# Layer 0's mixture of experts: from dense experts to tiles of routed rows, scattered and gathered through DRAM

### What does this kernel compute?

```python
    def _L0_ffn_ref(hidden_states, Wr, br, Wg_s, bg_s, Wu_s, bu_s, Wd_s, bd_s, Wg, bg, Wu, bu, Wd, bd):
        H, I, E, K = (256, 128, 32, 8)
...
        logits = jnp.dot(x.astype(jnp.float32), Wr) + br
        aff = jax.nn.sigmoid(logits)
        top_v, top_i = jax.lax.top_k(aff, K)
        top_w = top_v / (jnp.sum(top_v, axis=-1, keepdims=True) + 1e-09)
...
        w_full = w_full.at[jnp.arange(T)[:, None], top_i].set(top_w)
        shared = jnp.dot(silu(jnp.dot(x, Wg_s) + bg_s) * (jnp.dot(x, Wu_s) + bu_s), Wd_s) + bd_s
        gate = silu(jnp.einsum('th,ehi->eti', x, Wg) + bg[:, None, :])
        up = jnp.einsum('th,ehi->eti', x, Wu) + bu[:, None, :]
        down = jnp.einsum('eti,eih->eth', gate * up, Wd) + bd[:, None, :]
        routed = jnp.einsum('te,eth->th', w_full, down)
        return (shared + routed).reshape(b, s, h)
...
    x = x + _L0_ffn_ref(_layernorm(x, axis=-1), L0_ffn_Wr, L0_ffn_br, ...)
```

### What does the change do?

Layer 0's feed-forward part takes the form of layer 2's. Each of the 8 choices of a token becomes a row. The 16 token tiles form three sections of 4, 8 and 4 tiles, with 63, 95 and 63 tiles of rows, the most that padding can need; all 221 are worked, whatever their filling. Routing of the three sections comes first, with VectorE finding each row's place; GpSimd issues 128 scatters (one for each token tile and choice), and 128 gathers that bring results back. For a tile TensorE turns the rows, starts the gate and up sums with a bias product (the biases split in three bf16 parts, picked by a one-hot column), and reads the weights at the address of the tile's owner, a register. All 33 experts' weights are loaded whole. The shared expert and the down biases (chosen shares times `bd`, padded to 128 rows) come as 16 units behind the tiles. The DRAM rows are zeroed during layer 0's attention, and layer 2 uses the first of these buffers in place of its own, without zeroing it again.

```diff
+            nc.vector.memset(k.zeros[:, :], 0.0)
...
+            @block.sync
+            def _(sp):
+                for rows in k.routed:
+                    tiles = rows.shape[0] // P
+                    sp.dma_start(rows.rearrange("(i p) d -> p i d", p=P), k.zeros[:, :].unsqueeze(1).broadcast_to([P, tiles, DIM])).then_inc(k.zeroed, 16)
...
+    SIZES = (4, 8, 4)
+    FIRST = (0, 4, 12)
+    CHUNKS = ((0,), (1, 2), (3,))
+    TILES = [t * TOP + E - 1 for t in SIZES]
+    BEGIN = [sum(TILES[:g]) for g in range(3)]
+    ALL = sum(TILES)
+    UNITS = BATCH + ALL
+    BATCHED = 24
...
+        JOBS = (("x", 0, 0), ("x", 0, 1), ("route", 0), ("rank", 0), ("shift", 0), ("own", 0), ("choose", 0),
+                ("x", 1, 0), ("x", 1, 1), ("x", 2, 0), ("x", 2, 1), ("route", 1),
+                ("rank", 1), ("shift", 1), ("own", 1), ("choose", 1), ("choose", 2), ("x", 3, 0), ("x", 3, 1), ("route", 2),
+                ("rank", 2), ("shift", 2), ("own", 2), ("choose", 3))
...
+        def gather_at(g, j):
+            return (BEGIN[1] + 6 + j * 3 // 4, BEGIN[2] + 6 + j * 3 // 4, ALL)[g]
+        COMBINED = {}
+        for g in range(2):
+            for t in range(FIRST[g], FIRST[g] + SIZES[g]):
+                at = gather_at(g, TOP * (t - FIRST[g]) + TOP - 1) + 4
+                if at + 2 < ALL:
+                    for c in range(TOP):
+                        COMBINED.setdefault(at + c // 3, []).append((t, c))
+        for t in range(FIRST[2], FIRST[2] + 2):
+            for c in range(TOP):
+                COMBINED.setdefault(ALL + 8 + 6 * (t - FIRST[2]) + c // 5, []).append((t, c))
+        LEFT = sorted(set(range(BATCH)) - {t for pieces in COMBINED.values() for t, _ in pieces})
+        names = ("loaded weighted split measured rooted normed step act_took dve_took made marked weighed padded indexed upped silued "
+                 "multiplied hidden_turned hidden_copied downed out_taken tile_turned tile_copied combined read0 read1 read2 read3")
+        with phase(k, "experts", names) as (block, s), ExitStack() as more:
...
+            @block.sync
+            def _(sp):
+                for dst, src in first:
+                    sp.dma_start(dst, src).then_inc(s["loaded"], 16)
+                for part in range(4):
+                    at = slice(8 * part, 8 * part + 8)
+                    sp.dma_start(experts[:, at, :], k.w[n + "experts"][:, at, :]).then_inc(s["weighted"], 16)
+                for m in range(ALL + 7):
+                    if m < ALL:
+                        g = group_of(m)
+                        if m == BEGIN[g]:
+                            sp.wait_ge(k.scattered[g], 16 * TOP * SIZES[g])
+                        if m >= 4:
+                            sp.wait_ge(s["tile_turned"], m - 3)
+                        sp.dma_start(tile_in[:, m % 4, :], rows_dram[g][sl(m - BEGIN[g]), :]).then_inc(s[f"read{m % 4}"], 16)
+                    if m >= 7:
+                        j = m - 7
+                        g = group_of(j)
+                        sp.wait_ge(s["out_taken"], j + 1)
+                        sp.dma_start(back_dram[g][sl(j - BEGIN[g]), :], tile_out[:, j % 4, :]).then_inc(s[f"wrote{j % 4}"], 16)
+
+            @block.gpsimd
+            def _(pool):
+                pool.wait_ge(k.zeroed, 16 * len(rows_dram))
+                for g in range(3):
+                    for chunk in CHUNKS[g]:
+                        pool.wait_ge(s["indexed"], chunk + 1)
+                        for t in range(GROUP * chunk, GROUP * chunk + GROUP):
+                            for c in range(TOP):
+                                nc.gpsimd.indirect_dma_start(rows_dram[g][:, :], bass.IndirectOffsetOnAxis(index[:, t, c:c + 1], 0),
+                                                             rows[:, t, :], None).then_inc(k.scattered[g], 16)
+                for g in range(3):
+                    pool.wait_ge(k.scattered[g], 16 * TOP * SIZES[g])
+                for g in range(3):
+                    for r in range(4):
+                        pool.wait_ge(s[f"wrote{r}"], 16 * len(range(r, BEGIN[g] + TILES[g], 4)))
+                    for t in range(FIRST[g], FIRST[g] + SIZES[g]):
+                        if t >= 2:
+                            pool.wait_ge(s["combined"], t - 1)
+                        for c in range(TOP):
+                            nc.gpsimd.indirect_dma_start(rows[:, TOP * (t % 2) + c, :], None, back_dram[g][:, :],
+                                                         bass.IndirectOffsetOnAxis(index[:, t, c:c + 1], 0)).then_inc(k.gathered[t % 2], 16)
+
+            @block.tensor
...
+                def turn(m):
+                    if m == 0:
+                        for job in (("choose", 3), ("own", 2)):
+                            job_taken(pe, job)
+                    if m % BATCHED == 0:
+                        count = min(BATCHED, ALL - m)
+                        _, values = nc.values_load_multi_w_load_instructions(
+                            owner[0:1, m:m + count], engines=[mybir.EngineType.PE], min_val=0, max_val=E - 1,
+                            skip_runtime_bounds_check_because="the owners are clamped to the last expert")
+                        expert_of.update({m + j: value for j, value in enumerate(values)})
+                    pe.wait_ge(s[f"read{m % 4}"], 16 * (m // 4 + 1))
+                    if m >= 2:
+                        pe.wait_ge(s["tile_copied"], m - 1)
+                    for kt in range(KD):
+                        last = nc.tensor.transpose(turned_bank(m)[:, sl(kt)], tile_in[:, m % 4, sl(kt)], k.ident[:, :])
+                    last.then_inc(s["tile_turned"], 1)
+                def up(u):
+                    if u >= 2:
+                        pe.wait_ge(s["multiplied"], u - 1)
+                    t = u - ALL
+                    if is_tile(u):
+                        if u == 0:
+                            pe.wait_ge(s["weighted"], 16 * 4)
+                        nc.tensor.matmul(gate_bank(u), one_hot[:, u:u + 1].broadcast_to([3 * E, P]), bias_parts[:, :], start=True, stop=False)
+                        pe.wait_ge(s["tile_copied"], u + 1)
+                    else:
+                        nc.tensor.matmul(gate_bank(u), k.ident[:, 0:1].broadcast_to([P, P]), shared_bias[:, :], start=True, stop=False)
+                    for kt in range(KD):
+                        x = tileT[:, u % 2, sl(kt)] if is_tile(u) else xT[t // GROUP][:, kt, sl(t % GROUP)]
+                        last = nc.tensor.matmul(gate_bank(u), x, weight(u, 2 * kt * INNER, 2 * INNER), start=False, stop=kt == KD - 1)
+                    last.then_inc(s["upped"], 1)
+                def turn_hidden(u):
+                    pe.wait_ge(s["multiplied"], u + 1)
+                    if u >= 2:
+                        pe.wait_ge(s["hidden_copied"], u - 1)
+                    nc.tensor.transpose(hidden_bank(u), hidden[:, u % 2, :], k.ident[:, :]).then_inc(s["hidden_turned"], 1)
+                def down(u):
+                    if u >= 2:
+                        pe.wait_ge(s["out_taken"], u - 1)
+                    if not is_tile(u):
+                        t = u - ALL
+                        nc.tensor.matmul(out_bank(u), chosenT[t // GROUP][:, sl(t % GROUP)], bd[:, :], start=True, stop=False)
+                    pe.wait_ge(s["hidden_copied"], u + 1)
+                    nc.tensor.matmul(out_bank(u), hiddenT[:, u % 2, :], weight(u, 2 * KD * INNER, DIM), start=is_tile(u), stop=True).then_inc(s["downed"], 1)
+                for job in JOBS:
+                    make(job)
+                for u in range(-3, UNITS):
+                    if is_tile(u + 3):
+                        turn(u + 3)
+                    if 0 <= u + 2 < UNITS:
+                        up(u + 2)
+                    if u >= 0:
+                        down(u)
+                    if 0 <= u + 1 < UNITS:
+                        turn_hidden(u + 1)
...
+                def copy(m):
+                    act.wait_ge(s["tile_turned"], m + 1)
+                    if m >= 2:
+                        act.wait_ge(s["upped"], m - 1)
+                    nc.scalar.activation(tileT[:, m % 2, :], turned_bank(m), ACT.Copy).then_inc(s["tile_copied"], 1)
+                def silu(u):
+                    act.wait_ge(s["upped"], u + 1)
+                    if u >= 2:
+                        act.wait_ge(s["multiplied"], u - 1)
+                    nc.scalar.activation(gate[:, u % 2, :], gate_bank(u)[:, 0:INNER], ACT.Silu).then_inc(s["silued"], 1)
...
+                def mark(g):
...
+                        v.match_replace(rest[:, j, :], top[:, j, :], affinity[:, j, :], -1.0)
+                    for j in range(T):
+                        last = v.max_index(which[:, j, :], top[:, j, :], affinity[:, j, :])
+                    link(last)
+                    v.tensor_scalar(mine[:, 0:E * T].rearrange("p (e t) -> p t e", e=E), rest[:, 0:T, :], 0.0, None, ALU.is_lt).then_inc(s["marked"], 1)
```

(174 more changed lines are left out.)

194 lines of the change are left out of this document (168 added, 26 removed).

### What does the profiler show before the change?

How to read it: one execution, slowest core, us unless ns; L and a number is a source line. 1 busy time by engine, 2 the same in 40 slices (tenths; PEclk the granted TensorE clock), 3 DMA queues, 4 the chain that set the end, 5 groups by cost and what they waited for, 6 DMA issues and landing times. The chain is left out here.

```text
span 4752.3 us, 51878 instructions
## 1 busy us (share of the span) xinstructions
PE 3819.2 (80%) x17970; PEld 2154.0 (45%) x17974; DVE 2464.4 (52%) x4742; ACT 1770.3 (37%) x3743; POOL 690.7 (15%) x828
## 2 busy tenths in 40 slices
PE   6778499999978879944557757794859999998968
PEld 3555355555546545532344444454522333332545
DVE  5645344444432326547465465454258888884531
ACT  5757111111121214312223233241127777775411
POOL 3435100000000002210031131221031111111200
PEclk9878599999987879977757757796979999999979
DMA  1000000000000010000100000002230000000000
GB/s 51 16 1 1 11 20 20 20 20 10 10 23 0 0 37 1 1 27 0 38 1 0 0 0 0 19 1 107 64 95 14 14 21 14 21 8 19 1 20 18
DMA packets 52040, 88.39 MB, mean 19 GB/s; under 512 B 10239, under 2 KB 40002, under 8 KB 49146
## 3 DMA queue, kind: packets, MB, share of 16 engines
q1 hardware_dynamic: 50298, 81.55, 5.3%
q0 software_dynamic: 1536, 4.20, 0.3%
HBM read 69.20 MB, written 16.52 MB: 18 GB/s over the span
## 5 line engine op out<-in xcount | busy, mean ns | idle before, releaser
L3114 DVE TENSOR_REDUCE peaks<-ps 128x1 f32<-128x1024 f32 x512 | 608.8, 1220 | 149.5 <-PE ps L3060 144.3
L3142 ACT ACTIVATE attn<-ps 128x512 f32<-128x512 f32 x1024 | 535.4, 602 | 118.4 <-PE ps L3051 116.8
L1574 PE MATMUL ps<-xA,experts 128*128 128x512 f32 x1056 | 481.5, 601 | 23.0 <-PEq L58 23.0
L3060 PE MATMUL ps<-keys,queries 96*128 96x512 bf16 x1024 | 396.8, 393 | 19.3 <-DMA keys<-parts 15.5
L3051 PE MATMUL ps<-queries,keys 99*128 99x512 bf16 x1024 | 390.5, 385 | 3.5 <-ACT attn L3142 2.7
L1587 ACT ACTIVATE silu_gate<-ps,experts 128x512 f32<-128x512 f32 x132 | 90.7, 687 | 585.3 <-PE ps L1574 585.3
L1574 PEld LDWEIGHTS ps<-xA,experts 128*128 128x128 f32 x1056 | 202.4, 193 | 233.0 <-issue 227.2
L1603 DVE SCALAR_TENSOR_TENSOR x<-ps,share_now,x 128x256 f32<-128x256 f32 x528 | 219.0, 477 | 118.8 <-PE ps L1564 118.1
L3073 PE MATMUL ps<-attn,head_values 128*32 128x512 f32 x2048 | 272.4, 604 | 0.0
L1564 PE MATMUL ps<-experts,hidden 128*128 128x256 f32 x1056 | 247.7, 379 | 0.0
L1612 DVE SCALAR_TENSOR_TENSOR hidden<-ps,experts,silu_gate 128x512 f32<-128x512 f32 x132 | 99.1, 751 | 270.2 <-PE ps L1574 270.2
(11 more groups left out here) (565 smaller groups left out, 6937.8 us busy)
## 6 DMA issues: line engine op xcount, KB each, us to landing
experts<-in_L_ffn_experts SPq DMA_DIRECT2D x11, 1155.0 KB
experts<-in_L_ffn_experts SPq DMA_DIRECT2D x8, 1024.0 KB, 15.3
parts<-parts SPq DMA_DIRECT2D x48, 128.0 KB, 1.9
queries<-parts SPq DMA_DIRECT2D x96, 64.0 KB, 2.2
keys<-parts SPq DMA_DIRECT2D x96, 64.0 KB, 2.2
routed_rows<-zeros SPq DMA_DIRECT2D x1, 2944.0 KB, 11.2
tile_in<-routed_rows SPq DMA_DIRECT2D x23, 128.0 KB, 2.1
expert_rows<-tile_out SPq DMA_DIRECT2D x23, 128.0 KB, 1.7
```

The lines of the kernel that those rows point to most:

```text
L1574: last = nc.tensor.matmul(k.ps[:, base + m % 2, :], now[:, e, at + kt * INNER:at + (kt + 1) * INNER], xA[:, kt, sl(c, GT)], start=kt == 0, ...
L3060: last = nc.tensor.matmul(k.ps[:, SB + p % PB, :], queries[h % 3][0:ROWS, sl(t)], keys[h % 3][0:ROWS, sl(c, CHUNK)], start=True, stop=True)
L3114: v.tensor_reduce(peaks[:, r % 2, i // 2, i % 2:i % 2 + 1], k.ps[:, at:at + 2, :], AX.XY, ALU.max).then_inc(s["maxed"], 1)
L3142: nc.scalar.activation(attn[:, n % RING, :], bank(("score", n)), ACT.Exp, scale=1.0 / 16.0).then_inc(s["read"], 1)
```

### How long did it take before?

| | |
|---|---|
| time, median of 3 runs (lowest to highest) | 4755.65 us (4735.47 to 4756.31) |
| the profiled execution's own time | 4754.31 us |
| its span in the trace | 4752.3 us |
| its mean granted TensorE clock | 0.854 |

### Faster or slower?

Faster: a run takes 5.5% less time than it did.

The changed kernel takes 4490.17 us, median of 4 runs (4472.12 to 4494.74), beside 4747.23 us before in the same runs: the ratio is 0.9453, 95% interval 0.9415 to 0.9491, 257 us less.

The account below looks back on a forecast made before the run. TensorE was taken as the bound: tiles 475 us, shared units 40, routing and scatters 85, gathers' tail 15, filling and loads 15, sum 630 against 780. The 150 us gain less 15 gave 4620 us, range 4555 to 4710.

Parts of the forecast that it names:

- TensorE's streaming sets the pace: Layer 0's expert stage: TensorE sets the time where the change acts; the dense loop's 710 us for 132 units goes.
- the price of a tile: Layer 0's expert tiles: 2.1 us of TensorE work each, taken as 221 x 2.15 = 475 us.
- the forecast's pieces: TensorE work in one tile: three f32 products 1.42 us, three transposes 0.5, a small bf16 product 0.15.
- filling and register loads: Layer 0's new expert loop: pipeline filling and register loads add 15 us.
- The routing before: Ahead of the old dense expert loop: estimated at 70 us, making 780 us for the old stage.
- The new routing: Ahead of the new tile loop: routing on VectorE and the first 32 scatters take 85 us.
- 45 us and then 32 scatters: Ahead of the tiles: about 45 us of norm, top-8 and ranking, then 41 us for 32 scatters.
- Gathers and adds outlast the shared units: Behind the last tile: 32 gathers (41 us) and adds end about 15 us after the shared units' 40 us.
- The zeroing under layer 0's attention: Zeroing more DRAM rows lies hidden under layer 0's attention; the sum gives it no time.
- Layer 2 didn't move: Layer 2, which reuses the first zeroed buffer: forecast to hardly move.
- The rival, 3.0 us a tile from hand-overs: Tiles' small steps don't hide behind two buffers: 188 us eats the gain, 4810 us; slower given 0.07.
- small waits: Whole stage: 15 us of the 150 us gain kept back for them.

### Why was the prediction right in its direction and wrong in its size?

The forecast was 4620 us, 4555 to 4710; the kernel takes 4490, a gain of 257 us where 135 was forecast. That TensorE's streaming sets the pace before and after was right; the price of a tile was not, and what stands ahead of the tiles is another chain than the forecast's.

**The main cause of the gain.** The stage was bound by TensorE before and is bound by it after, and TensorE streams less: 132 dense units of 5.16 us (681 us) became 221 tiles of 1.74 us (385 us) and 16 shared units. The experts' stretch fell from 715 to 467 us, which is 248 of the 267 us between the two profiled executions (257 by the medians). TensorE's granted clock was 0.98 to 1.00 in the dense loop and in the tiles, so the clock is no part of it. That streaming sets the pace was shown by doing the gate and up products of each tile twice: the tile grew by what the pass streams, from 1.74 to 2.60 us, and the kernel by 172 us.

**The step that failed: the price of a tile.** The forecast took 2.15 us for a tile from busy sums, a sum per line over the number of its instructions: 0.236 us for half of a 256-column f32 product, 0.15 to 0.20 for a transpose. Measured from start to start these are 0.216 and 0.11, and the tile 1.74. Of the 0.41 us too much, 0.12 lie in the three products, 0.17 in the three transposes, 0.04 in the bias product, and 0.08 are rounding up, as the forecast's pieces make 2.07. A busy sum counts the end of a matmul that runs under the start of the next, and where lines alternate each line counts it. Layer 2's tiles in the trace before already showed it: 4.84 us by busy sums, 4.12 from start to start, so the price could have been had. The dense loop, beside which the tiles were set, had been taken at its elapsed 710 us, so only the new side was priced too dear. The tiles were put at 475 us and filling and register loads at 15; together they took 409, so this term alone was 81 us too dear.

The Trainium skill says on the page "Perfetto Trace Analysis" (its opening note, and "Identifying the Most-Contended Engine") that matmul busy time is a bad metric of how close a kernel is to its peak, because matmuls are pipelined. The trace agrees that it misleads, with the 4.84 and 4.12 us of layer 2's tile, but not in the direction: that section says that pipelined instructions look smaller in the trace, and here the sum over lines came out larger than the time.

**What the tiles took beyond streaming.** 409 less 385 is 24 us. Every 24 tiles the program loads the next owners' numbers into TensorE's registers; these nine tiles take 1.1 to 2.0 us longer, 14 us in all. Some 8 us lie in 18 tiles around VectorE's weighted adds, each 0.4 to 0.6 us longer: with three adds beside its usual work VectorE takes 2.29 us for a tile. Filling the pipeline took 1.3 us.

**The routing, wrong twice.** The routing before was put at 70 us and took 112. The new routing was put at 85 and took 106, by another mechanism than the forecast's "45 us and then 32 scatters": the scatters of the first section were done 23 us before the first tile, and the routing of all three sections, which TensorE works through before its first tile, was the path. The forecast's own chain was priced well, 84 us from cross-attention to the first rows being read; it was not the last to end. Moving the zeroing to the start of the stage bears that out: scatters came 64 us later, the first tile only 40. So a loss of 15 us was forecast and there was a gain of 6, together 21 us. Both routings were put too low, by 42 and by 21 us; that half of the larger error cancelled was luck.

**What held.** Gathers and adds outlast the shared units: 58 us from the last tile to the last add, against 55 forecast, and without the shared units and down biases the time was the same by its ratio to before (0.9454 and 0.9453). The zeroing under layer 0's attention shows no cost in the trace (cross-attention's last matmul ended at 485.0 us, before at 490.9, and at 484.4 with the zeroing moved away), but five other kernels that zero there ended it at 490 to 494 us, so a cost of some microseconds isn't ruled out. Zeroing there is worth 39 us against zeroing at the stage's start. Layer 2 didn't move: from its first normalized row to its last gather 212 us in both traces.

**The rival, 3.0 us a tile from hand-overs, did not come; hand-overs are the next limit, at 1.60 us.** With half of the gate and up products left out, the tile fell to 1.60 us and not to the streamed 1.31, and the kernel by 24 us. VectorE evicts a tile before it copies the next tile's hidden part, and that puts down product, eviction, copy and next down product in a ring of 1.60 us. With the copy ahead of the eviction, and still half the products, the tile took 1.38 us and the kernel 31 us less. With all products the swap changed nothing (ratio 0.9468 against 0.9453), as streaming at 1.74 us covers the ring.

The forecast kept back another 15 us for small waits; those that the trace shows are already in the 409 us. By the traces the stage gained 253 us where the sum had 150: 81 by tiles, 21 by routing, 5 by the dense loop's last adds, which ran on to 1318, less 3 by the end.

### What carries over to other kernels?

Price TensorE from the start of one unit to the start of the next in the timeline, never from a line's busy sum, and look for a loop of the same kind in the trace before. Beside the streamed time of a loop, add up its ring of hand-overs (down product, eviction, copy, down product: 1.60 us here): the longer of the two is the pace here, and cutting the shorter one alone (the swap, with all products) brought nothing. What stands ahead of a stage is the slowest of several chains; find each chain's end before adding them up.

### What did the runs show of the hardware?

A scatter of 128 rows of 1 KB keeps GpSimd 0.96 us and starts 1.27 us after the last one, but the longest took 2.76 us. All engines' timeline of after at that place:

```profile
554.57 2.00 DVE L1888 TENSOR_TENSOR is_it<-is_it,slots 128x1024 f32<-128x1024 f32 x1
554.65 2.76 POOL L1633 DMA_INDIRECT routed_rows<-rows,index  x1 [0.30 <-issue]
```

It started 0.08 us after a VectorE operation on 1024 elements with two inputs in SBUF and ended 0.84 us after that. The other slow ones (1.74 to 2.22 us, at 549.8, 560.3 and 584.0) also lie against operations of this kind, though one scatter that ran into such an operation (at 557.7) took its 0.96 us. With the zeroing moved to the start of the stage all 128 scatters came behind the last such operation, which ended at 584.4, and none took more than 1.20 us:

```profile
L1630 POOL DMA_INDIRECT routed_rows<-rows,index x128: 957/963/1202, 587.3 to 748.4; - x128
```

So in these traces the slow scatters come with VectorE's long operations. Why is not shown. The Trainium skill's page "SBUF — State Buffer", "SBUF: two separate sides", says that VectorE and GpSimd share a pair of ports that one of them holds for a whole instruction; for a VectorE operation with two inputs in SBUF it says so only against a GpSimd operation that reads SBUF. The scatters take their row numbers from a tile in SBUF, so the 2.76 us beside 0.96 are in keeping with it, but no run here shows the ports. It cost nothing here, as the scatters had time to spare.

Three DMAs of 8, 12 and 8 MB of zeros ran at 340 to 350 GB/s under layer 0's attention; in this trace cross-attention ended no later than without them (485.0 us beside 490.9 and 484.4).
